# A fused attention and mixture-of-experts kernel on eight cores: late constants loaded on their own, six raw weight buffers, and small work moved between engines

## The chip, the cores and the metric

The kernel runs on the 8 cores of one Trainium2 chip. The 32 batches of 64 rows are split into 4 batches per core, and no core talks to another. A core has TensorE (PE; its weight loads are listed as PEld), VectorE (DVE), ScalarE (ACT), GpSimd (POOL) and SyncE (SP), which here only issues DMAs. The metric is the time on the device in microseconds (us) of the slowest core, as the median of several runs.

## The reference, cut to what matters

```python
def reference(x, ctx_2048, g_xattn, g_ffn, Wq, bq, Wk, bk, Wv, bv, Wo, bo, Wg, W1, W2, W3):
    # attention: q from x, k and v from ctx, 8 heads of 8 channels, rotary positions on q and k
    x = x + tanh(g_xattn[0]) * xattn(layernorm(x), ctx_2048, Wq, bq, Wk, bk, Wv, bv, Wo, bo)
    # 8 experts of 176 units, the best 2 of each row weighted by a softmax over their two scores
    x = x + tanh(g_ffn[0]) * ffn(layernorm(x), Wg, W1, W2, W3)
    return x
```

x and ctx are 32 x 64 x 256 in float32; the sequence is the last axis (256), the channels are the 64 rows. In ffn every expert is computed for every row: silu of the first up product times the second, weighted, then the down product.

## The kernel before, in words

A core takes its 4 batches as 2 pairs of 128 rows. One pair's attention is 4 groups of 4 heads, so there are 8 groups, numbered 0 to 7; groups 0 to 3 belong to pair 0. Every engine runs a list of instructions written out by hand, and semaphores tie them together; the order in the code is the order on the engine.

**The start.** SP loads, in this order, pair 0's input (x and ctx), the projection weights wp, the table of constants tab, pair 1's input, and four pieces of raw up weights. TensorE projects keys and queries of pair 0 into PSUM (st_bank), VectorE turns them by the rotary tables in tab (lines 716 to 721). Products in float32r are made of a rounded part and a remainder: ScalarE rounds (kq_hi, lines 639 and 645), and GpSimd or VectorE subtracts (kq_lo, lines 1005 and 725). For pair 1 ScalarE copies the projections with bias into rot_a and rot_b (lines 554, 555), and GpSimd turns, rounds and splits them by itself (lines 963 to 969). ScalarE also builds the selection matrices sel_r from tab (line 625) and the rows of ones in the masked keys kM (line 617). V is projected from a weight that lies in tab (line 292), into pv_bank, and VectorE copies it into vE, which GpSimd has cleared.

**The loop over groups.** For group n TensorE stacks keys and queries by selection products (lines 311, 321), ScalarE copies the stack to kqS (line 565), and SP moves the four head parts from kqS into kM, three buffers, by four DMAs of 24 rows (line 245; group 0 is masked by engines instead). TensorE makes scores (line 336), VectorE takes their row maxima (line 755), TensorE adds these to the stacked queries (line 346), ScalarE copies that to qM (line 578), once a group; TensorE makes the turned scores (line 360), ScalarE takes exponentials (line 584), and TensorE weighs V (line 374). For every second group VectorE normalises the result (lines 764 to 775; line 771 scales the heads). In turn n of the loop TensorE works on the scores of groups n and n + 1, the turned scores of group n - 1 and the stack of group n + 2.

**Weights.** GpSimd rounds (line 977) and splits (line 981) 8 pieces of up weights and 4 of down weights, each 128 x 704 elements or a little more, from a ring of RAW = 4 raw buffers w_raw. SP loads a piece when a buffer's last piece has been split. The SP queue is a list too: a load that waits for a buffer holds back the moves behind it, and a move that waits for scores holds back the loads behind it. A move of group n into kM waits until the turned scores of group n - 3 have used the buffer.

**The rest.** After the loop come the second normalisation, the gate, the up products (line 396), tanh and the products of the two halves on VectorE, and the down products (line 443).

Of the kernel before, what the change touches and what calls it, by code (L numbers as in the profile page):

```python
# [29 lines left out]
E, HID = 8, 176  # L30
# [26 lines left out]
A_IOTA = A_ID + P  # L57
A_WO = A_IOTA + E
A_GATES = A_WO + C + 1
A_WV = A_GATES + 2  # L60
A_ALL = A_WV + P


LOAD = 2 * CW
RAW = 4
# [21 lines left out]
def build(nc, xc_in, w_proj, table, w_up, w_down, out):  # L87
    xc_d = xc_in.rearrange("(n b) c t -> n (b c) t", b=2)
    o_d = out.rearrange("(n b) c t -> n (b c) t", b=2)
    with ExitStack() as stack:  # L90
# [11 lines left out]
        xt, ct = xc[:, :, 0, :], xc[:, :, 1, :]  # L102
        wp = sb("wp", [P, 4, P])
        tab = sb("tab", [P, A_ALL])
        cosT, sinT = tab[:, A_COS:A_COS + T], tab[:, A_SIN:A_SIN + T]
        bias = [tab[:, A_BIAS + i:A_BIAS + i + 1] for i in range(5)]
        ident, iota8 = tab[:, A_ID:A_ID + P], tab[:, A_IOTA:A_IOTA + E]
        wo, gts, wv = tab[:, A_WO:A_WO + C + 1], tab[:, A_GATES:A_GATES + 2], tab[:, A_WV:A_WV + P]
# [53 lines left out]
        wp_in, tab_in = sem("wp_in"), sem("tab_in")  # L162
# [13 lines left out]
        k_hi0, k_rest, q_hi0 = sem("k_hi0"), sem("k_rest"), sem("q_hi0")  # L176
        rope_copied, v_copied = sem("rope_copied"), sem("v_copied")
# [20 lines left out]
        GATE = 12  # L198
        ROPE_K, ROPE_Q, ROPE_1 = 3, 6, 10
# [26 lines left out]
        def _(sp):  # L226
# [3 lines left out]
            sp.dma_start(xc[:, 1].rearrange("p i t -> p (i t)"), xc_d[1]).then_inc(x_in[1], 16)  # L230

# [14 lines left out]

            for i in range(RAW):
                load_up(i)
            mask_k(1)
            mask_k(2)  # L250
            mask_k(3)
            load_up(RAW)
            mask_k(4)
            load_up(RAW + 1)
            mask_k(5)
            load_up(RAW + 2)
            load_up(RAW + 3)
            mask_k(6)
            mask_k(7)
            for i in range(DN_LOADS):  # L260
                sp.wait_ge(up_split, 1 + UP_LOADS + i - RAW)
                sp.dma_start(load_raw(UP_LOADS + i), dn_piece(w_down, i)).then_inc(dn_in[i], 16)
# [6 lines left out]
        def _(pe):  # L269
# [19 lines left out]
            def project_v(p):  # L289
                pe.wait_ge(tab_in, 16)  # L290
                for s in range(TC):
                    mm = pe.matmul(pv_bank[:, p * T + s * P:p * T + (s + 1) * P], ct[:, p, s * P:(s + 1) * P], wv,
                                   start=True, stop=True)
                mm.then_inc(v_proj, 1)


            def stack_k(n):
# [6 lines left out]
                elif n == GPP:  # L304
                    pe.wait_ge(rope[1], ROPE_1)
# [19 lines left out]
            def score(n, h):  # L325

                if n == 0:
                    pe.wait_ge((k_masked, k_masked_d)[h // 2], h % 2 + 1)
# [127 lines left out]
            project_v(0)  # L456
            warm(WARM_K)
            stack_k(0)
            project_v(1)
# [89 lines left out]
        def _(act):  # L549
            def copy_rope(i):  # L550
# [3 lines left out]
                nc.scalar.activation(rot_a[:, 1, i, :], src[:, 0:T], ACT.Identity, bias=bias[2 * i]).then_inc(rope_copied, 1)  # L554
                nc.scalar.activation(rot_b[:, 1, i, :], src[:, T:2 * T], ACT.Identity, bias=bias[2 * i + 1]).then_inc(rope_copied, 1)
# [40 lines left out]
            def tanh(m):  # L596
                act.wait_ge(u_done, m + 1)
                if m < 2:
                    act.wait_ge(rope[1], ROPE_1)
# [36 lines left out]
            nc.scalar.activation(tg[:], gts[:], ACT.Tanh).then_inc(tanh_g, 1)  # L636
            ones(1, (k_zeroed, 2), 0)
            act.wait_ge(rope[0], ROPE_K)
            nc.scalar.activation(kq_hi[:, 0, 0, :], rot_a[:, 0, 0, :], ACT.Identity).then_inc(k_hi0, 1)
            ones(1, (k_zeroed, 2), 1)  # L640
            ones(1, (k_zeroed, 2), 2)
            act.wait_ge(tanh_g, 1)
            nc.scalar.activation(tgh[:], tg[:, 1:2], ACT.Identity, scale=0.5).then_inc(tanh_g, 1)
            act.wait_ge(rope[0], ROPE_Q)
            nc.scalar.activation(kq_hi[:, 0, 1, :], rot_a[:, 0, 1, :], ACT.Identity).then_inc(q_hi0, 1)
            mask_k(0, 0)
            mask_k(0, 1)
            copy_q(0)
            ones(1, (k_zeroed, 2), 3)
            copy_kq(1)  # L650
            copy_rope(0)
            copy_rope(1)
            copy_kq(2)


            copy_qm(0)
            for n in range(1, GROUPS - 1):
                expo(n - 1, 0)
                expo(n - 1, 1)
                if n + 2 < GROUPS:  # L660
# [37 lines left out]
        def _(dve):  # L698
# [13 lines left out]
            def rotate():  # L712
# [10 lines left out]
                def lo(i):  # L723
                    dve.wait_ge(q_hi0, 1)
                    nc.vector.tensor_tensor(kq_lo[:, 0, i, :], rot_a[:, 0, i, :], kq_hi[:, 0, i, :].bitcast(F32),
                                            ALU.subtract).then_inc(rope[0], 1)
# [6 lines left out]
                add(1, 5)  # L733
                norm_stats(1)
                lo(1)
# [8 lines left out]
            def copy_v(p):  # L744
                dve.wait_ge(v_proj, p + 1)
                dve.wait_ge(v_ones, 2)
# [122 lines left out]
            mask_k(0, 2)  # L869
# [76 lines left out]
        def _(pool):  # L946
# [5 lines left out]

            def norm_x(p):
# [4 lines left out]
            def rotate(i):  # L958

                a, b, hi, lo = (t[:, 1, i, :] for t in (rot_a, rot_b, kq_hi, kq_lo))  # L960
# [3 lines left out]
                pool.wait_ge(rope[1], 5 * i + 2)  # L964
                nc.gpsimd.tensor_tensor(a, a, b, ALU.add).then_inc(rope[1], 1)  # L965
                pool.wait_ge(rope[1], 5 * i + 3)
                nc.gpsimd.tensor_scalar(hi, a, 1.0, 0.0, ALU.mult, ALU.add).then_inc(rope[1], 1)
                pool.wait_ge(rope[1], 5 * i + 4)
                nc.gpsimd.tensor_tensor(lo, a, hi.bitcast(F32), ALU.subtract).then_inc(rope[1], 1)
# [28 lines left out]
            pool.wait_ge(x_normed[0], 1)  # L998
            nc.gpsimd.memset(vE[:], 0.0).then_inc(v_ones, 1)
            pool.wait_ge(v_ones, 1)  # L1000
# [96 lines left out]
```

## Time and profile before

| | us |
|---|---|
| median of 3 runs (83.93 to 84.34) | 84.3 |
| the profiled execution | 83.76 |
| its span on the slowest core, core 1 (the others 78.8 to 81.5) | 81.9 |
| TensorE busy in it | 71.8 (88%) |
| VectorE | 58.6 (72%) |
| GpSimd | 47.1 (58%) |
| ScalarE | 43.5 (53%) |

The span runs from a core's first instruction to its last; 1.9 us of the execution lie around it. The granted clock of TensorE is full on all cores. The chain of waits follows the work that ended last back from the end, at each step to what released it; a link that is a DMA counts from its issue to its landing. In a timeline a row gives the start, the time, the engine, the line, and, in brackets, how long the engine had been idle before and for what; rows of equal neighbours are merged ("x4"). The times of matmuls overlap, so their sum is more than the time that passed.

### The profile page before, as it was taken

Reading aid. Unit: us, or ns where it says so; the run is one execution under the profiler, and the core shown is the slowest. Engines: PE = TensorE matmul, PEld = TensorE weight load, DVE = VectorE, ACT = ScalarE, POOL = GpSimd, SP = SyncE. Lnnn points to the kernel's source line nnn. Section 1 sums busy time; section 2 is a strip of 40 time slices with the busy share of each in tenths; the row PEclk is TensorE's granted clock in tenths of the full one; section 3 lists DMA queues with packets and bytes.
Section 4 is the critical chain, followed back from the end, with each engine's and each line's share of the span. In section 5 each row is a group of like instructions: output and inputs, shape, how many; then the busy total and the mean of one; then the engine's idle time right before and its main releaser. Section 6 shows DMA issues by size and latency. Waiting matters only on the chain.

```text
span 81.9 us, 1645 instructions; the slowest of 8 cores (78.8 to 81.9 us)
## 1 busy us (share of the span) xinstructions
PE 71.8 (88%) x540; PEld 57.8 (71%) x540; DVE 58.6 (72%) x140; ACT 43.5 (53%) x93; POOL 47.1 (58%) x56
## 2 busy tenths in 40 slices
PE   4996497977999999994897999999989999999970
PEld 1353485866869695964664567967969999999960
DVE  5372988967686679961999963779997888388520
ACT  6970989277978778771843764542134222135200
POOL 7637338799999999999990428006589900000000
PEclk9999999999999999999999999999999999999999
DMA  0798980000113434391015940000000000001001
GB/s 5 243 195 234 308 302 18 24 25 24 32 30 46 180 67 170 70 288 62 12 36 140 399 165 12 0 0 0 0 0 0 8 0 0 0 0 64 0 0 64
DMA packets 3607, 6.60 MB, mean 81 GB/s; under 512 B 624, under 2 KB 1552, under 8 KB 3600
## 3 DMA queue, kind: packets, MB, share of 16 engines
q1 hardware_dynamic: 3600, 6.51, 26.5%
q8 instruction: 4, 0.07, 0.4%
q14 instruction: 3, 0.02, 0.1%
HBM read 5.55 MB, written 0.26 MB: 71 GB/s over the span
## 4 chain that ended last, share of the span: by engine, by line
PE 39%; POOL 21%; DMA 14%; DVE 13%; issue 4%; ACT 3%; SPq 2%; DVEq 0%; POOLq 0%
DMA xc<-in_xc_dram 9%; POOL wup_lo L981 8%; PE s_bank L396 7%; PE stk_bank L396 6%; DMA kM<-kqS 5%; PE pv_bank L443 5%; PE aux L443 5%; PE pv_bank L374 4%; POOL wup_hi L977 4%; PE st_bank L360 3%; DVE oT L771 2%; PE st_bank L433 2%; DVE h L845 2%; DVE mpl L755 2%; POOL rot_a L965 2%
## 5 line engine op out<-in xcount | busy, mean ns | idle before, releaser
L755 DVE TENSOR_REDUCE mpl<-s_bank 128x2 fp32r<-128x512 f32 x32 | 20.7, 681 | 7.3 <-PE s_bank L336 7.0
L584 ACT ACTIVATE probs<-st_bank 128x512 f32<-128x512 f32 x32 | 18.5, 598 | 9.1 <-PE st_bank L360 8.3
L336 PE MATMUL s_bank<-kM,kqS 128*128 128x256 f32 x64 | 13.8, 299 | 2.2 <-DMA kM<-kqS 1.0
L981 POOL TENSOR_TENSOR wup_lo<-w_raw,wup_hi 128x704 fp32r<-128x704 f32 (+1 forms) x8 | 13.7, 1710 | 0.7
L360 PE MATMUL st_bank<-qM,kM 128*128 128x256 f32 x64 | 13.3, 290 | 0.8 <-ACT qM L578 0.7
L336 PEld LDWEIGHTS s_bank<-kM,kqS 128*128 128x128 f32 x64 | 9.6, 189 | 3.4 <-issue 2.1
L360 PEld LDWEIGHTS st_bank<-qM,kM 128*128 128x128 f32 x64 | 9.9, 189 | 1.8 <-ACT qM L578 1.1
L374 PE MATMUL pv_bank<-probs,vE 128*32 128x256 f32 x128 | 8.6, 385 | 0.0
L990 POOL TENSOR_TENSOR wdn_lo<-w_raw,wdn_hi 128x704 fp32r<-128x704 f32 x4 | 6.8, 1700 | 1.7 <-DVE oT L771 1.5
L986 POOL TENSOR_SCALAR wdn_hi<-w_raw 128x704 fp32r<-128x704 f32 x4 | 3.1, 779 | 7.9 <-DVE oT L771 5.0
L609 ACT ACTIVATE hT_hi<-st_bank 128x512 fp32r<-128x512 f32 (+1 forms) x6 | 3.4, 562 | 7.0 <-PE st_bank L433 6.9
L977 POOL TENSOR_SCALAR wup_hi<-w_raw 128x704 fp32r<-128x704 f32 (+1 forms) x8 | 6.3, 789 | 0.0
L273 PE MATMUL s_bank<-zeros_b 128*128 128x512 bf16 x12 | 5.2, 568 | 1.2 <-DVE zeros_b L860 1.2
L374 PEld LDWEIGHTS pv_bank<-probs,vE 128*32 128x32 f32 x128 | 3.3, 109 | 2.5 <-ACT probs L584 0.2
L617 ACT ACTIVATE kM<-kM 32x256 fp32r<-32x256 f32 x12 | 5.0, 412 | 0.3
L602 ACT ACTIVATE rot_a<-s_bank 128x352 f32<-128x352 f32 x4 | 1.9, 462 | 5.5 <-PE s_bank L396 5.5
L853 DVE TENSOR_TENSOR hT_lo<-st_bank,hT_hi 128x512 fp32r<-128x512 f32 (+1 forms) x6 | 3.8, 639 | 1.2 <-ACT hT_hi L609 1.2
L396 PE MATMUL s_bank<-wup_hi,xT_hi 128*128 128x352 f32 (+1 forms) x16 | 4.2, 342 | 0.0
L396 PE MATMUL stk_bank<-wup_hi,xT_hi 128*128 128x352 f32 x16 | 4.1, 339 | 0.0
L396 PE MATMUL s_bank<-wup_hi,xT_lo 128*128 128x352 f32 (+1 forms) x16 | 3.9, 324 | 0.0
L396 PE MATMUL s_bank<-wup_lo,xT_hi 128*128 128x352 f32 (+1 forms) x16 | 3.9, 324 | 0.0
L396 PE MATMUL stk_bank<-wup_lo,xT_hi 128*128 128x352 f32 x16 | 3.9, 324 | 0.0
(141 smaller groups left out, 166.3 us busy)
## 6 DMA issues: line engine op xcount, KB each, us to landing
w_raw<-in_w_up_dram SPq DMA_DIRECT2D x6, 352.0 KB, 4.5
w_raw<-in_w_down_dram SPq DMA_DIRECT2D x4, 352.0 KB, 4.6
w_raw<-in_w_up_dram SPq DMA_DIRECT2D x2, 356.0 KB, 8.6
kM<-kqS SPq DMA_DIRECT2D x28, 24.0 KB
xc<-in_xc_dram SPq DMA_DIRECT2D x2, 256.0 KB, 5.4
tab<-in_table_dram SPq DMA_DIRECT2D x1, 424.0 KB, 6.5
wp<-in_w_proj_dram SPq DMA_DIRECT2D x1, 256.0 KB, 3.7
out_dram<-res SPq DMA_DIRECT2D x2, 128.0 KB, 1.7
```

The lines of the kernel that those rows point to most:

```text
L273: pe.matmul(to[:], zeros_b[:, 0:P], zeros_b[:], start=True, stop=True)
L336: mm = pe.matmul(s_bank[h % 2][:, t * T:(t + 1) * T], kqS[:, n % 2, 0, t * P:(t + 1) * P], kM[:, n % KBUF, h, :], start=True, stop=True)
L360: mm = pe.matmul(st_bank[h % 2][:, s * T:(s + 1) * T], kM[:, n % KBUF, h, s * P:(s + 1) * P], qM[:, n % 2, :], start=True, stop=True)
L374: mm = pe.matmul(pv_bank[Q * j:Q * j + Q, 0:T], vE[:, p, s, e, b * GH + j, :], probs[:, n % 2, j, s, :], start=(e == 0 and s == 0), stop=( ...
L396: mm = pe.matmul(to, a[i](k), b[j](k), start=(first and n == 0 and k == 0), stop=(last and n == 2 and k == KD - 1))
L443: mm = pe.matmul(y_bank[p][:, 0:T], a[:, j % HBUF, i * P:(i + 1) * P], w[:, b0 + i, :], start=(b0 + i == 0 and m == 0), stop=(b0 + i == FC ...
L584: nc.scalar.activation(probs[:, n % 2, h, :, :].rearrange("p s t -> p (s t)"), st_bank[h % 2][:], ACT.Exp, scale=SCALE).then_inc(exp_done, 1)
L617: nc.scalar.activation(kM[rows, buf, j, :], kM[rows, buf, (j + 1) % GH, :].bitcast(F32), ACT.Identity, bias=1.0).then_inc(k_ones, 1)
L755: nc.vector.tensor_reduce(mpl[:, n % 2, :, Q * h + MROW:Q * h + MROW + 1].rearrange("p t o -> p (t o)"), s_bank[h % 2][:].rearrange("p (t ...
L977: nc.gpsimd.tensor_scalar(up_piece(wup_hi, i), load_raw(i), 1.0, 0.0, ALU.mult, ALU.add).then_inc(up_rounded, 1)
L981: nc.gpsimd.tensor_tensor(up_piece(wup_lo, i), load_raw(i), up_piece(wup_hi, i).bitcast(F32), ALU.subtract).then_inc(up_split, 1)
L990: nc.gpsimd.tensor_tensor(dn_piece(wdn_lo, i), load_raw(UP_LOADS + i), dn_piece(wdn_hi, i).bitcast(F32), ALU.subtract).then_inc(dn_split, 1)
```

## The change

- The table tab is cut in two. The first keeps the rotary tables, the biases and the identity (645 columns instead of 848); a second, tab_l (203 columns: V's weight, the expert numbers, the output weight, the gates), is loaded by a fifth DMA behind pair 1's input. Who needs it waits for late_in.
- RAW goes from 4 to 6. Four up pieces are still loaded at the start; then every group's moves are followed by one load, up or down, and three down loads stand behind the last moves.
- On ScalarE the four fills of ones for kM's second buffer stand ahead of K's rounding; masks of group 0, the copy of group 1's stack and the rope copies of pair 1 stand in another order; the two roundings of pair 1 are ScalarE's now (round_kq), one behind the first qM copy, one inside the first turn of the loop.
- VectorE makes both remainders of pair 0, ahead of pair 1's statistics, and masks one head part of group 0, no longer two.
- GpSimd clears vE in two halves, the first ahead of pair 0's inverse root and the second behind K's rope sum, and splits pair 1's keys and queries after both rotations.
- On TensorE V of pair 1 is projected right behind V of pair 0, and the stack of group 2 comes ahead of the projection of pair 1's queries.

The diff, without the table's packing on the host and the renamed waits:

```diff
-RAW = 4
+RAW = 6
...
             sp.dma_start(tab[:], table).then_inc(tab_in, 16)
             sp.dma_start(xc[:, 1].rearrange("p i t -> p (i t)"), xc_d[1]).then_inc(x_in[1], 16)
+            sp.dma_start(tab_l[:], late).then_inc(late_in, 16)
...
+            def load_down(i):
+                sp.wait_ge(up_split, 1 + UP_LOADS + i - RAW)
+                sp.dma_start(load_raw(UP_LOADS + i), dn_piece(w_down, i)).then_inc(dn_in[i], 16)
+
+            for i in range(UP_EARLY):
                 load_up(i)
             mask_k(1)
...
+            for n in range(2, GROUPS):
+                mask_k(n)
+                i = UP_EARLY + n - 2
+                if i < UP_LOADS:
+                    load_up(i)
+                else:
+                    load_down(i - UP_LOADS)
+            for i in range(UP_EARLY + GROUPS - 2 - UP_LOADS, DN_LOADS):
+                load_down(i)
...
             project_k(1, aux)
             project_v(0)
+            project_v(1)
             warm(WARM_K)
             stack_k(0)
-            project_v(1)
...
             score(0, 3)
+            stack_k(2)
+            stack_q(2)
             for r in range(2):
                 project_q(1, st_bank[0], r)
-            stack_k(2)
-            stack_q(2)
...
+            def round_kq(i):
+                act.wait_ge(rope[1], 3 * i + 3)
+                nc.scalar.activation(kq_hi[:, 1, i, :], rot_a[:, 1, i, :], ACT.Identity).then_inc(hi_rounded, 1)
...
+                lo(0)
+                lo(1)
                 norm_stats(1)
-                lo(1)
                 norm_moments(1)
...
-            mask_k(0, 2)
             mask_k(0, 3)
...
+            def clear_v(p):
+                nc.gpsimd.memset(vE[:, p], 0.0).then_inc(v_ones, 1)
+                pool.wait_ge(v_ones, 2 * p + 1)
+                for e in range(2):
+                    ones = nc.gpsimd.memset(vE[:, p, :, e, :, DEN + e:DEN + e + 1].rearrange("p s h o -> p s (h o)"), 1.0)
+                ones.then_inc(v_ones, 1)
...
+            clear_v(0)
             pool.wait_ge(pool_consts, 1)
             inverse_root(0, ln1, root1, mv, veps, rstd)
...
+            pool.wait_ge(rope[0], ROPE_K)
+            clear_v(1)
             inverse_root(1, ln1, root1, mv, veps, rstd)
             norm_x(1)
-            pool.wait_ge(tab_in, 16)
-            for i in range(2):
-                rotate(i)
+            rotate(0)
+            rotate(1)
+            lo(0)
+            lo(1)
```

The order on SP, from the moves of groups 1 to 3 (x12) to the down loads, before:

```order
L245 DMA kM<-kqS 24x256 x12
L235 DMA w_raw<-in_w_up_dram 128x704
L245 DMA kM<-kqS 24x256 x4
L235 DMA w_raw<-in_w_up_dram 128x704
L245 DMA kM<-kqS 24x256 x4
L235 DMA w_raw<-in_w_up_dram 128x704 x2
L245 DMA kM<-kqS 24x256 x8
L262 DMA w_raw<-in_w_down_dram 128x704 x4
```

The pair of loads ahead of group 6's moves is gone in the changed kernel, and from group 3 on every group's moves have one load ahead. The same place on SP now, from the moves of groups 1 and 2 (x8):

```order
L249 DMA kM<-kqS 24x256 x8
L239 DMA w_raw<-in_w_up_dram 128x704
L249 DMA kM<-kqS 24x256 x4
L239 DMA w_raw<-in_w_up_dram 128x704
L249 DMA kM<-kqS 24x256 x4
L239 DMA w_raw<-in_w_up_dram 128x704
L249 DMA kM<-kqS 24x256 x4
L239 DMA w_raw<-in_w_up_dram 128x704
L249 DMA kM<-kqS 24x256 x4
L253 DMA w_raw<-in_w_down_dram 128x704
L249 DMA kM<-kqS 24x256 x4
L253 DMA w_raw<-in_w_down_dram 128x704 x3
```

Each load stands behind the moves of one group and ahead of those of the next. On ScalarE, from the table's landing to the copy of group 1's stack (kqS, 128x512), before:

```order
L625 ACTIVATE sel_r<-tab 128x2x16x8 x2
L625 ACTIVATE sel_r<-tab 128x32x8
L636 ACTIVATE tg<-tab 128x2
L617 ACTIVATE kM<-kM 32x256
L639 ACTIVATE kq_hi<-rot_a 128x256
L617 ACTIVATE kM<-kM 32x256 x2
L643 ACTIVATE tgh<-tg 128x1
L645 ACTIVATE kq_hi<-rot_a 128x256
L571 ACTIVATE kM<-st_bank 24x256 x2
L559 ACTIVATE kqS<-stk_bank 128x256
L617 ACTIVATE kM<-kM 32x256
L565 ACTIVATE kqS<-stk_bank 128x512
```

The fills of ones (kM from kM) are spread around the two roundings of pair 0 (kq_hi). The same place on ScalarE now:

```order
L633 ACTIVATE sel_r<-tab 128x2x16x8 x2
L633 ACTIVATE sel_r<-tab 128x32x8
L625 ACTIVATE kM<-kM 32x256 x4
L647 ACTIVATE kq_hi<-rot_a 128x256
L649 ACTIVATE tg<-tab_l 128x2
L651 ACTIVATE kq_hi<-rot_a 128x256
L558 ACTIVATE rot_a<-aux,tab 128x256
L579 ACTIVATE kM<-st_bank 24x256
L567 ACTIVATE kqS<-stk_bank 128x256
L579 ACTIVATE kM<-st_bank 24x256 x2
L573 ACTIVATE kqS<-stk_bank 128x512
```

All four fills now stand ahead of both roundings, a rope copy (rot_a) and a third mask came in. On ScalarE at the head of the loop, from the rope copies of pair 1's queries, before:

```order
L554 ACTIVATE rot_a<-st_bank,tab 128x256
L555 ACTIVATE rot_b<-st_bank,tab 128x256
L565 ACTIVATE kqS<-aux 128x512
L578 ACTIVATE qM<-stk_bank 128x256
L584 ACTIVATE probs<-st_bank 128x512 x2
L565 ACTIVATE kqS<-stk_bank 128x512
L584 ACTIVATE probs<-st_bank 128x512
L578 ACTIVATE qM<-stk_bank 128x256
```

There the exponentials (probs) stand next to each other. The same place on ScalarE now, with the copy of group 2's stack ahead:

```order
L573 ACTIVATE kqS<-aux 128x512
L558 ACTIVATE rot_a<-st_bank,tab 128x256
L558 ACTIVATE rot_b<-st_bank,tab 128x256
L586 ACTIVATE qM<-stk_bank 128x256
L563 ACTIVATE kq_hi<-rot_a 128x256
L592 ACTIVATE probs<-st_bank 128x512 x2
L563 ACTIVATE kq_hi<-rot_a 128x256
L573 ACTIVATE kqS<-stk_bank 128x512
L592 ACTIVATE probs<-st_bank 128x512
L586 ACTIVATE qM<-stk_bank 128x256
```

The two roundings of pair 1 (kq_hi) stand between the first qM copy and the copy of group 3's stack.

## Rows read from the trace of the kernel before

**Rows 1.** The cores: span of each and its granted clock
```profile
core 1: 81.9 us, clock 1.000
...
core 5: 81.5 us, clock 1.000
```

**Rows 2.** Chain of waits on core 1: start, us, what
```profile
33.72 4.34 DMA kM<-kqS
```

**Rows 3.** Timeline of TensorE, core 1: start, us, engine, line, operation
```profile
9.31 1.13 PE L278 MATMUL aux<-xc,wp 128*128 128x256 f32 x4 [1.52 <-DMA xc<-in_xc_dram]
...
21.59 0.40 PE L360 MATMUL st_bank<-qM,kM 128*128 128x256 f32 x2
...
28.67 0.45 PE L336 MATMUL s_bank<-kM,kqS 128*128 128x256 f32 x2
...
38.11 0.50 PE L336 MATMUL s_bank<-kM,kqS 128*128 128x256 f32 x2 [1.04 <-DMA kM<-kqS]
```

**Rows 4.** Timeline of SP, core 1: loads of up weights and moves
```profile
24.63 0.56 SPq L235 DMA_DIRECT2D w_raw<-in_w_up_dram  x1
...
25.59 3.02 SPq L245 DMA_DIRECT2D kM<-kqS  x4
...
32.60 1.02 SPq L235 DMA_DIRECT2D w_raw<-in_w_up_dram  x2
```

**Rows 5.** Timeline of ScalarE, core 1: the last three qM copies
```profile
37.11 0.38 ACT L578 ACTIVATE qM<-aux 128x256 fp32r<-128x256 f32 x1 [0.35 <-PE aux L346]
...
42.54 0.38 ACT L578 ACTIVATE qM<-stk_bank 128x256 fp32r<-128x256 f32 x1 [0.77 <-PE stk_bank L346]
...
47.63 0.38 ACT L578 ACTIVATE qM<-stk_bank 128x256 fp32r<-128x256 f32 x1 [0.80 <-PE stk_bank L346]
```

**Rows 6.** Timeline of ScalarE, core 5: the sixth and seventh qM copy
```profile
37.38 0.38 ACT L578 ACTIVATE qM<-aux 128x256 fp32r<-128x256 f32 x1 [0.35 <-PE aux L346]
...
42.52 0.39 ACT L578 ACTIVATE qM<-stk_bank 128x256 fp32r<-128x256 f32 x1 [0.77 <-PE stk_bank L346]
```

**Rows 7.** Timeline of ScalarE, core 2: the last three qM copies
```profile
35.85 0.38 ACT L578 ACTIVATE qM<-aux 128x256 fp32r<-128x256 f32 x1 [0.35 <-PE aux L346]
...
40.13 0.38 ACT L578 ACTIVATE qM<-stk_bank 128x256 fp32r<-128x256 f32 x1 [0.77 <-PE stk_bank L346]
...
44.53 0.38 ACT L578 ACTIVATE qM<-stk_bank 128x256 fp32r<-128x256 f32 x1 [0.77 <-PE stk_bank L346]
```

**Rows 8.** Timeline of VectorE, core 1: line 771, three of four
```profile
32.05 1.14 DVE L771 TENSOR_TENSOR oT<-oT,rden 128x128 f32<-128x128 f32 x1
...
41.54 1.79 DVE L771 TENSOR_TENSOR oT<-oT,rden 128x128 f32<-128x128 f32 x1
...
48.88 0.29 DVE L771 TENSOR_TENSOR oT<-oT,rden 128x128 f32<-128x128 f32 x1
```

**Rows 9.** Timeline of GpSimd, core 1: first rounding, last split
```profile
21.84 0.79 POOL L977 TENSOR_SCALAR wup_hi<-w_raw 128x712 fp32r<-128x712 f32 x1
...
41.49 1.69 POOL L981 TENSOR_TENSOR wup_lo<-w_raw,wup_hi 128x704 fp32r<-128x704 f32 x1
```

**Rows 10.** Timeline of ScalarE, core 1: the start and the first turn
```profile
8.12 1.03 ACT L625 ACTIVATE sel_r<-tab 128x256 fp32r<-128x256 f32 x3 [2.41 <-DMA tab<-in_table_dram]
...
9.15 0.40 ACT L617 ACTIVATE kM<-kM 32x256 fp32r<-32x256 f32 x1
...
11.03 0.42 ACT L645 ACTIVATE kq_hi<-rot_a 128x256 fp32r<-128x256 f32 x1
...
17.51 0.39 ACT L578 ACTIVATE qM<-stk_bank 128x256 fp32r<-128x256 f32 x1
...
19.94 0.59 ACT L565 ACTIVATE kqS<-stk_bank 128x512 fp32r<-128x512 f32 x1
...
21.03 0.39 ACT L578 ACTIVATE qM<-stk_bank 128x256 fp32r<-128x256 f32 x1
```

**Rows 11.** The page: rate of transfers in 40 slices of the span
```profile
GB/s 5 243 195 234 308 302 18 24 25 24 32 30 46 180 67 170 70 288 62 12 36 140 399 165 12 0 0 0 0 0 0 8 0 0 0 0 64 0 0 64
```

More of the change, by code:

```diff
@@ L56 @@
 A_ID = A_BIAS + 5
[L57 to L61, printed above, removed]
+A_ALL = A_ID + P
+L_WV = 0
+L_IOTA = L_WV + P
+L_WO = L_IOTA + E
+L_GATES = L_WO + C + 1
+L_ALL = L_GATES + 2
 LOAD = 2 * CW
-RAW = 4
+RAW = 6
 UP_LOADS, DN_LOADS = NCH * KD, FCH * T // LOAD
@@ L84, in rope_tables, with build @@
     return np.concatenate([cos, sin], axis=1).astype(np.float32)
-def build(nc, xc_in, w_proj, table, w_up, w_down, out):
+def build(nc, xc_in, w_proj, table, late, w_up, w_down, out):
     xc_d = xc_in.rearrange("(n b) c t -> n (b c) t", b=2)
@@ L304, in stack_k @@
                 elif n == GPP:
-                    pe.wait_ge(rope[1], ROPE_1)
+                    pe.wait_ge(lo_split, 2)
                 if n >= STK:
@@ L598, in tanh @@
                 if m < 2:
-                    act.wait_ge(rope[1], ROPE_1)
+                    act.wait_ge(lo_split, 2)
                 else:
@@ L635, in _ @@
             select(2, slice(1, 3))
-            nc.scalar.activation(tg[:], gts[:], ACT.Tanh).then_inc(tanh_g, 1)
-            ones(1, (k_zeroed, 2), 0)
+            for j in range(GH):
+                ones(1, (k_zeroed, 2), j)
             act.wait_ge(rope[0], ROPE_K)
             nc.scalar.activation(kq_hi[:, 0, 0, :], rot_a[:, 0, 0, :], ACT.Identity).then_inc(k_hi0, 1)
-            ones(1, (k_zeroed, 2), 1)
-            ones(1, (k_zeroed, 2), 2)
+            act.wait_ge(late_in, 16)
+            nc.scalar.activation(tg[:], gts[:], ACT.Tanh).then_inc(tanh_g, 1)
+            act.wait_ge(rope[0], ROPE_Q)
+            nc.scalar.activation(kq_hi[:, 0, 1, :], rot_a[:, 0, 1, :], ACT.Identity).then_inc(q_hi0, 1)
+            copy_rope(0, 0)
+            mask_k(0, 0)
+            copy_q(0)
+            mask_k(0, 1)
+            mask_k(0, 2)
+            copy_kq(1)
+            copy_rope(0, 1)
             act.wait_ge(tanh_g, 1)
             nc.scalar.activation(tgh[:], tg[:, 1:2], ACT.Identity, scale=0.5).then_inc(tanh_g, 1)
[L644 to L652, printed above, removed]
             copy_kq(2)
+            copy_rope(1, 0)
+            copy_rope(1, 1)
             copy_qm(0)
+            round_kq(0)
             for n in range(1, GROUPS - 1):
@@ L659, in _ @@
                 expo(n - 1, 1)
+                if n == 1:
+                    round_kq(1)
                 if n + 2 < GROUPS:
@@ L958, in rotate @@
             def rotate(i):
-                a, b, hi, lo = (t[:, 1, i, :] for t in (rot_a, rot_b, kq_hi, kq_lo))
+                a, b = rot_a[:, 1, i, :], rot_b[:, 1, i, :]
                 pool.wait_ge(rope_copied, 2 * i + 2)
@@ L1062 @@
     iota = _np.broadcast_to(_np.arange(E, dtype=_np.float32)[None, :], (P, E))
-    table = _np.concatenate([rope_tables(), biases, _np.eye(P, dtype=_np.float32), iota, w_o, gates, w_proj[:, 4]], axis=1)
-    w_proj = w_proj[:, 0:4]
+    table = _np.concatenate([rope_tables(), biases, _np.eye(P, dtype=_np.float32)], axis=1)
+    late = _np.concatenate([w_proj[:, 4], iota, w_o, gates], axis=1)
     ups = [a["L0_ffn_W" + n].reshape(E * HID, KD, P) for n in "12"]
@@ L1075 @@
     xc = _np.concatenate([a["x"], a["ctx_2048"]], axis=2)
-    given = {"xc": xc, "w_proj": w_proj, "table": table, "w_up": w_up, "w_down": w_down}
+    given = {"xc": xc, "w_proj": w_proj[:, 0:4], "table": table, "late": late, "w_up": w_up, "w_down": w_down}
     nc = _bacc.Bacc("TRN2", target_bir_lowering=False, num_devices=CORES)
```

62 lines of the change are left out of this document (20 added, 42 removed).

## The prediction, made before the changed kernel ran

> **What bounds the kernel now.** I read the cores first, then the chain of waits, then ScalarE's copies of qM, one per group, as a clock for the loop, and last the four engines around the places that the change touches. The time is that of the slowest core, and two cores set it, core 1 (81.9 us) and core 5 (81.5) [rows 1]. In the chain of core 1 one link is neither compute nor a first load: a move of masked keys, issued at 33.72, lands after 4.34 us [rows 2]. TensorE had then been idle for 1.04 us at the first score of group 6 [rows 3]. The SP rows tell why: two loads of raw up weights were issued at 32.60, just ahead of that move, while the move of group 4 had a single load ahead of it (24.63, then the move at 25.59) [rows 4], and TensorE took its result at 28.67 without a wait [rows 3]. So a move behind one load is there within 28.67 - 25.59 = 3.08 us, and one behind two needs 4.34.
>
> The qM copies give the price. From the sixth to the seventh core 1 takes 42.54 - 37.11 = 5.43 us [rows 5], core 5 takes 42.52 - 37.38 = 5.14 [rows 6], and core 2, whose list of waits has none for a move, takes 40.13 - 35.85 = 4.28 [rows 7]. The stall is worth 1.15 us on core 1 and 0.86 on core 5. In the next group core 1 takes 47.63 - 42.54 = 5.09 and core 2 44.53 - 40.13 = 4.40: another 0.69. VectorE shows its cause: the scaling of the heads, line 771, takes 0.29 us when alone (48.88) and 1.79 at 41.54 [rows 8], when GpSimd's last split of the up weights had begun at 41.49 for 1.69 [rows 9]. It ends as the split does. At 32.05, under an earlier split, the same line takes 1.14.
>
> **Part by part: the loads.** With six raw buffers the loads of pieces 4 and 5 need no buffer back, and each load now stands alone between two moves, right behind the moves of one group and about a period ahead of the next. Group 6's moves have one load ahead of them, no longer two. By the 3.08 us above I count the stall as gone: -1.15 on core 1, -0.86 on core 5. The bounds are zero (the wait stays) and these. The price is that the moves of groups 3 and 7, which had no load right ahead, now have one; by the same 3.08 that is nothing, with little to spare, and a rival below takes it up. The three down loads behind the last moves stay where they were in effect, and the first comes earlier; no one waits for it in the loop, so it counts zero.
>
> **The first loads.** The first table shrinks from 848 to 645 columns, 102 KB less of 424. The first 8.12 us bring that table, and pair 1's input is there at 9.31 [rows 10, 3]. In the slices of 2 us from 4 to 10 us the core moved 195 to 308 GB/s [rows 11], so 102 KB are worth some 0.4 us (an estimate from these figures, 0.33 to 0.53): the table at about 7.7, pair 1 at 8.9, and the late constants, with which the same bytes have been moved as before with pair 1, near 9.3. Their first user on TensorE is V's projection, behind pair 1's key projection (1.13 us from 8.9, so 10.0): 0.7 us to spare. Bounds: 0 to -0.5.
>
> **What ScalarE makes of it.** From the table's landing ScalarE is a queue in itself. Before, it ran three selections (1.03 us from 8.12), the gates' tanh, one fill of ones (9.15, 0.40), K's rounding and more, and rounded Q at 11.03, 2.91 after the table [rows 10]. Now all four fills stand before K's rounding: 1.03 + 4 x 0.40 + 0.42 (K, as the row at 11.03) + 0.2 (the tanh of two elements, between nothing and a fill's 0.40) = 3.3, so Q's rounding begins 3.3 after the table, at 7.7 + 3.3 = 11.0. That is where it was. VectorE's remainders, now both its own, wait for these two roundings, so K's stack on TensorE ends a little later and Q's at the same time; what GpSimd gives up there (one remainder) or does in halves (clearing V) was not on the path. Behind that, ScalarE has the two rope copies of pair 1's keys spread around the masks, and between the projection of pair 1's queries and the first qM copy it still has two copies. I take the first qM copy at 17.5 as before [rows 10], plus 0.1: bounds -0.5 (the table's 0.4 kept and some) to +0.5 (no earlier table).
>
> **The first turn of the loop.** Two roundings move from GpSimd to ScalarE. The first stands behind the first qM copy, in the gap before the first exponential, which needs scores that TensorE makes from that copy: zero. The second stands between the second exponential and the copy of stack 3 (19.94) [rows 10]. It needs 0.42, as the rounding at 11.03, and pushes the second qM copy from 21.03 to about 21.45, done at 21.84. TensorE used it at 21.59 [rows 3] and now starts near 21.85: +0.26 on every core; TensorE is busy for all of the next two turns, so I do not give it back. Bounds 0 to 0.42.
>
> **GpSimd.** It loses two roundings but waits for the second one from ScalarE; its splits, which began at 21.84 [rows 9], begin about 0.3 earlier. Against a loop that is 0.3 later this moves the splits some 0.6 ahead of VectorE's line 771. The first collision (1.14) shrinks by about half a us, of which I count 0.2 as felt, since the row maxima behind it feed TensorE; the second, on core 1 alone, goes, because without the stall the line comes before the last split: -0.69 there.
>
> **The sum.** Core 1: 81.9 - 1.15 - 0.69 - 0.2 + 0.26 + 0.1 = 80.2. Core 5: 81.5 - 0.86 - 0.2 + 0.26 + 0.1 = 80.8, now the slowest. The span falls by 1.1, the profiled execution's 83.76 to 82.7. The median of the runs is 84.3, 0.5 above that execution, and I take the difference off the median: **83.2 us**.
>
> **The rivals.** First, **the collision on every core**. If the splits run ahead of the loop by more than some 1.2 us (twice what I work out), line 771 in group 6 falls into the last split everywhere, as on core 1 now, and 0.69 comes back: 84.3 - 1.1 + 0.69 = 83.9. For it speaks that two roundings leave GpSimd ahead of the splits; against it that it still waits for the rounding on ScalarE's queue. The Trainium skill's page "SBUF — State Buffer", section "Who interferes with whom", says that a VectorE instruction with two inputs in SBUF waits out a GpSimd instruction that reads SBUF, for all of its length, and not one that only writes. By that rule the collision costs up to a whole split, and the clearing of V costs VectorE's rope sums nothing; the trace agrees on the former, 1.79 against 0.29.
>
> Second, **slower: a load ahead of every move**. Five groups of moves, 3 to 7, now follow a load closely. It decides at 3.08 us: a move that lands in 3.5 makes TensorE wait 0.4 in each of five groups, 2.0 us in sum, and the time is 83.2 + 2.0 = 85.2. For it speaks that 3.08 is only an upper bound without knowledge of the slack, and that all eight cores load at the same time; against it that the move at 25.59 came 0.96 after its load, and that now the loads go out right behind the moves before, so the lead is not shorter.
>
> Third, **the late constants come late**. Against it stands that pair 1's input came only 9.31 - 8.12 = 1.2 us behind a table four times as large as the late constants; for it, that they are short rows behind four other loads and ahead of four large ones. Should they land twice as long behind pair 1, at 8.9 + 2.4 = 11.3, V's projection, which could run at 10.0, would wait 1.3 us in front of the first stack on TensorE; with 0.4 of slack, since that stack waits for K's remainder, the start would be 0.9 later: 84.1.
>
> Fourth, **the start without a gain**: the table lands when it did, ScalarE's longer queue is then felt in full, +0.4 on every core: 83.6 to 83.8. That the change does not do what it says is excluded for the loads, whose order shows it.
>
> **How the numbers follow.** Forecast 0.58, collision 0.12, load ahead of moves 0.13, late constants 0.07, start without gain 0.10. A measurement of this kernel tells about 0.5% from no change, 0.42 us: 83.9 to 84.7 is the same. The forecast and the fourth rival lie below 83.9, though the latter barely, so I give faster 0.65, same 0.22, slower 0.13. The range takes the forecast with a start 0.6 shorter, no cost in the first turn and the first collision gone for good (another 0.3): 83.2 - 0.6 - 0.26 - 0.3 = 82.0. On the other side it takes the collision (83.9) with a start without a gain (0.4) and 0.3 of the stall left: 84.6.
>
> **What would show it.** Right: no wait of TensorE for moves over 0.2 us in any group; sixth to seventh qM copy at 4.3 on all cores; line 771 under 0.6 us in group 6; second qM copy about 0.3 later against the first than 21.03 - 17.51 = 3.52; splits beginning about 4 us behind the first qM copy; Q's rounding 3.3 us behind the selections' start. Wrong: waits for moves in groups 3, 4, 5 or 7, line 771 at 1.7 us on most cores, or TensorE waiting for the late constants.

## The result, and the profile after

| | us | ratio to before, same chip |
|---|---|---|
| predicted | 83.2 (82.0 to 84.6) | |
| kernel before, beside the first row below | 84.07 (83.93 to 84.34) | |
| changed kernel, first measurement | 81.94 (81.74 to 84.08) | 0.971 [0.967, 0.976] |
| second, second set below (before: 83.62) | 81.81 | 0.980 [0.975, 0.986] |
| third, third set (before: 83.67) | 81.64 | 0.974 [0.969, 0.978] |

Faster, as forecast, but by 2.0 to 2.9% where 1.3% was forecast, and just below the range. The rows are of the second measurement's profiled execution, 81.71 us, since in the first one core 5 ran its start at a lower clock; means over executions below leave out those that were disturbed. The cores are now close together (the other five 78.6 to 79.5); before, they went from 78.8 to 81.9 [rows 1]:

```profile
core 1: 79.5 us, clock 1.000
...
core 3: 79.9 us, clock 1.000
...
core 5: 79.5 us, clock 0.997
```

Core 3, now the slowest, on ScalarE (as [rows 10] and [rows 5]): the start and the first turn, then qM copies four to eight.

```profile
7.60 1.03 ACT L633 ACTIVATE sel_r<-tab 128x256 fp32r<-128x256 f32 x3 [1.88 <-DMA tab<-in_table_dram]
8.54 1.71 ACT L625 ACTIVATE kM<-kM 32x256 fp32r<-32x256 f32 x4
...
10.70 0.40 ACT L651 ACTIVATE kq_hi<-rot_a 128x256 fp32r<-128x256 f32 x1
...
17.22 0.39 ACT L586 ACTIVATE qM<-stk_bank 128x256 fp32r<-128x256 f32 x1
...
20.96 0.39 ACT L586 ACTIVATE qM<-stk_bank 128x256 fp32r<-128x256 f32 x1
...
28.56 0.38 ACT L586 ACTIVATE qM<-stk_bank 128x256 fp32r<-128x256 f32 x1 [0.32 <-PE stk_bank L350]
...
33.22 0.39 ACT L586 ACTIVATE qM<-stk_bank 128x256 fp32r<-128x256 f32 x1 [0.46 <-PE stk_bank L350]
...
37.08 0.38 ACT L586 ACTIVATE qM<-aux 128x256 fp32r<-128x256 f32 x1 [0.34 <-PE aux L350]
...
41.25 0.39 ACT L586 ACTIVATE qM<-stk_bank 128x256 fp32r<-128x256 f32 x1 [0.77 <-PE stk_bank L350]
...
45.65 0.39 ACT L586 ACTIVATE qM<-stk_bank 128x256 fp32r<-128x256 f32 x1 [0.77 <-PE stk_bank L350]
```

From the sixth copy to the seventh it takes 41.25 - 37.08 = 4.17 us, then 4.40: the stall (5.43 and 5.14 before) is gone, and on all eight cores, 4.17 to 4.18. What is new stands between the fourth and fifth copy: 4.66, where the loads alone (below) give 4.18. (From here on a turn is the time from one qM copy to the next: turn 6 held the stall, and turn 4 is the one that needs group 4's moves.) SP of the same core (as [rows 4]) and two first scores on TensorE (as [rows 3]), of groups 4 and 6:

```profile
24.36 0.56 SPq L239 DMA_DIRECT2D w_raw<-in_w_up_dram  x1
25.29 3.02 SPq L249 DMA_DIRECT2D kM<-kqS  x4
...
32.67 0.56 SPq L239 DMA_DIRECT2D w_raw<-in_w_up_dram  x1
33.79 3.03 SPq L249 DMA_DIRECT2D kM<-kqS  x4
36.86 0.56 SPq L253 DMA_DIRECT2D w_raw<-in_w_down_dram  x1
```

```profile
28.79 0.50 PE L340 MATMUL s_bank<-kM,kqS 128*128 128x256 f32 x2 [0.26 <-DMA kM<-kqS]
...
36.88 0.45 PE L340 MATMUL s_bank<-kM,kqS 128*128 128x256 f32 x2
```

Group 6's score, which had stood for 1.04 us [rows 3], waits for nothing. Group 4's waits for a move issued at 25.29 that came 3.5 us later, with one load 0.93 ahead of it; this link stands in the core's chain of waits (as [rows 2]):

```profile
25.29 3.46 DMA kM<-kqS
```

Over the eight cores turn 4 takes 4.17 to 4.66 us; on three of them it is 4.17 or 4.18.

VectorE's scaling of the heads (line 785, which was 771) and the GpSimd rows beside it, as [rows 8, 9]:

```profile
32.22 0.87 DVE L785 TENSOR_TENSOR oT<-oT,rden 128x128 f32<-128x128 f32 x1
40.26 0.45 DVE L785 TENSOR_TENSOR oT<-oT,rden 128x128 f32<-128x128 f32 x1
```

```profile
21.10 0.79 POOL L998 TENSOR_SCALAR wup_hi<-w_raw 128x712 fp32r<-128x712 f32 x1
...
32.18 0.78 POOL L998 TENSOR_SCALAR wup_hi<-w_raw 128x704 fp32r<-128x704 f32 x1
...
39.79 0.78 POOL L998 TENSOR_SCALAR wup_hi<-w_raw 128x704 fp32r<-128x704 f32 x1
```

On this core the line now meets a rounding of 0.78 us and no longer a split of 1.7, and ends 0.13 and 0.14 us behind it (32.22 + 0.87 = 33.09 against 32.18 + 0.78 = 32.96; 40.71 against 40.57). On other cores it still begins under a split, but near the split's end. GpSimd and VectorE of core 1:

```profile
30.44 1.69 POOL L1002 TENSOR_TENSOR wup_lo<-w_raw,wup_hi 128x704 fp32r<-128x704 f32 x1
```

```profile
31.84 0.45 DVE L785 TENSOR_TENSOR oT<-oT,rden 128x128 f32<-128x128 f32 x1
```

Over all cores the line takes 0.43 to 0.90 us the first time (1.13 to 1.17 before) and 0.28 to 0.87 the second, in group 6.

The page's rate of transfers (as [rows 11]): the pair of loads in one slice (288) is gone, five peaks of 172 to 198 GB/s stand evenly apart, and of the down loads behind the last moves, three now and four before, the tail is gone (20 behind the 383, where 165 stood behind the 399).

```profile
GB/s 4 284 156 279 282 291 41 12 36 25 56 182 60 172 47 187 37 191 35 198 32 138 383 20 12 0 0 0 0 0 0 8 0 0 0 0 66 0 0 66
```

### The profile page after: what moved, and what is told of

Same layout as the page of the kernel before. It is cut to its first block, busy times and chain, and to the rows that moved or that the text cites. A ratio compares the mean times of both kernels' runs of the same rounds, so it can differ in the third digit from the quotient of the medians.

```text
span 82.3 us, 1647 instructions; the slowest of 8 cores (79.0 to 82.3 us)
## 1 busy us (share of the span) xinstructions
PE 72.5 (88%) x540; PEld 59.1 (72%) x540; DVE 57.1 (69%) x140; ACT 44.3 (54%) x96; POOL 45.6 (55%) x56
## 4 chain that ended last, share of the span: by engine, by line
PE 63%; DMA 14%; DVE 12%; issue 4%; ACT 2%; SPq 2%; DVEq 0%
DMA xc<-in_xc_dram 9%; PE pv_bank L378 9%; PE s_bank L340 8%; PE st_bank L364 7%; PE s_bank L400 7%; PE stk_bank L400 6%; PE pv_bank L447 5%; PE aux L447 5%; DMA kM<-kqS 4%; DVE mpl L769 4%; PE st_bank L437 2%; DVE h L859 2%; PE pv_bank L296 2%; PE stk_bank L350 2%; DVE oT L778 2%
## 5 line engine op out<-in xcount | busy, mean ns | idle before, releaser
L967 POOL MEMSET vE<- 128x1024 f32 x2 | 1.9, 951 | 4.0 <-DVE rot_a L734 4.0
L400 PE MATMUL stk_bank<-wup_hi,xT_lo 128*128 128x352 f32 x16 | 3.9, 323 | 0.0
```

The source lines that it names most:

```text
L400: mm = pe.matmul(to, a[i](k), b[j](k), start=(first and n == 0 and k == 0), stop=(last and n == 2 and k == KD - 1))
```

## Experiments: the loads

The theory: the order of the loads makes nearly all of the difference, by the stall at group 6. The rivals: the new start and the work moved between engines carry it; or the new order of the loads brings a cost that eats the gain. The first set shares a kernel before of 83.68 us; the changed kernel was not in it, and its ratios are those of the table above.

**The loads alone.** The kernel before with the changed SP list and ring, all else as it was:

```diff
-RAW = 4
+RAW = 6
...
-            load_up(RAW)
-            mask_k(4)
...
+            for n in range(2, GROUPS):
+                mask_k(n)
...
+                    load_up(i)
+                else:
+                    load_down(i - UP_LOADS)
```

> The kernel before with six raw buffers and the changed order of loads on SP, and nothing else of the change. Theory A (the loads make the gain: the stall at group 6's moves, up to 1.15 us on a core; the collision of line 771 with the last split, 0.69 on the late cores; and the first down load, whose late landing held GpSimd's rounding in front of the second normalisation and put the first up product 0.24 to 0.38 us later on four of eight cores): ratio 0.972 to 0.980, first up product 2.44 us behind the last qM copy on every core, sixth to seventh qM copy 4.2 to 4.3. Theory B (the reordered small work shortens the start and the loop, the loads give the 1.1 us of the prediction at most): ratio 0.985 to 0.99.

Measured: 82.0 us, ratio 0.979 [0.972, 0.986]. Turns of 3.52, 4.0, 3.84, 4.18, 4.0, 4.17 and 4.40 us, alike on all cores within 0.05. So the loads by themselves bring about 2%, which the changed kernel's 0.971 to 0.980 cannot be told from.

**Everything but the loads.** The changed kernel with the old list and ring:

```diff
-RAW = 6
+RAW = 4
...
+            load_up(RAW + 2)
+            load_up(RAW + 3)
+            mask_k(6)
+            mask_k(7)
+            for i in range(DN_LOADS):
```

> The changed kernel with four raw buffers and the old order of loads. Theory A: no gain, ratio 0.995 to 1.005; stall at group 6 of 0.4 to 1.2 us on most cores and the first up product up to 0.4 us late on some. Theory B: ratio 0.985 to 0.99. If GpSimd's lead matters, the last split starts earlier against line 771 than before and the collision is on more cores.

Measured: 83.67, ratio 0.998 [0.994, 1.002]: no change. The stall is back (4.29 to 5.39), and line 785 takes 1.2 to 1.8 us in group 6 on five cores of eight, where only core 1 had it before. The rows of core 0, GpSimd and VectorE:

```profile
40.30 1.69 POOL L1002 TENSOR_TENSOR wup_lo<-w_raw,wup_hi 128x704 fp32r<-128x704 f32 x1
```

```profile
40.33 1.82 DVE L785 TENSOR_TENSOR oT<-oT,rden 128x128 f32<-128x128 f32 x1
```

GpSimd is earlier by the two roundings, the loop late by the stall, and the two meet. So the mechanism of the prediction's first rival is real, but only where the stall remains. The rule of the Trainium skill on the page "SBUF — State Buffer", section "Who interferes with whom", that a VectorE instruction with two inputs in SBUF contends with a GpSimd instruction that reads SBUF, and that the one that issues second is blocked for the whole of the other, agrees with these rows: VectorE, second each time, ended 0.13 us behind a rounding's end above, and at 42.15 against 40.30 + 1.69 = 41.99 here.

**One load moved.** The kernel before, where the last load of up weights goes behind group 6's moves:

```diff
             load_up(RAW + 2)
-            load_up(RAW + 3)
             mask_k(6)
+            load_up(RAW + 3)
             mask_k(7)
```

> The kernel before with four buffers and one line moved: the last up load goes behind group 6's moves, no longer in front of them with another. Theory A: the stall at group 6 goes (sixth to seventh qM copy 4.3 us on all cores, no wait of TensorE for a move over 0.3) and the collision with it, the late first down load stays: ratio 0.978 to 0.985. If two loads are not the cause of the late move, the stall stays and the ratio is 1.0.

Measured: 82.84, ratio 0.988 [0.980, 0.995]. Turn 6 takes 4.17 to 4.18 us on every core, and line 771 in it 0.55. Core 5, which had lost 0.86 us there, on SP and at group 6's first score on TensorE:

```profile
31.79 0.56 SPq L235 DMA_DIRECT2D w_raw<-in_w_up_dram  x1
32.89 3.03 SPq L245 DMA_DIRECT2D kM<-kqS  x4
35.96 0.56 SPq L235 DMA_DIRECT2D w_raw<-in_w_up_dram  x1
```

```profile
36.20 0.45 PE L336 MATMUL s_bank<-kM,kqS 128*128 128x256 f32 x2
```

One load is ahead of the moves, the other behind them, and the score waits for nothing. One line thus takes the whole stall away, and with it the collision. But the loads alone were at 82.0: something else in their order is worth the rest. The way from the last qM copy to the first up product shows it: 2.44 us on all cores with the loads alone, 2.43 to 2.79 here, 2.68 to 2.82 on cores 3, 5, 6 and 7 before.

**The first down load.** In the changed kernel it stands ahead of group 7's moves. Undone:

```diff
-                else:
-                    load_down(i - UP_LOADS)
-            for i in range(UP_EARLY + GROUPS - 2 - UP_LOADS, DN_LOADS):
+            for i in range(DN_LOADS):
                 load_down(i)
```

> The changed kernel with all four down loads behind group 7's moves, so that the first lands as late as before; the moves of group 7 have no load ahead. If that landing is what held the second normalisation, the first up product comes 2.7 to 2.8 us behind the last qM copy on some cores, no longer 2.44, and the time is 0.2 to 0.4 us above the changed kernel (ratio 0.974 to 0.977). If it is nothing, as the prediction had it, 0.971 as the changed kernel.

Measured: 82.51, ratio 0.982 [0.974, 0.990]; the changed kernel's intervals overlap this one, so the time alone does not decide. The stall stays away, and that way is 2.70 to 2.86 us on cores 3 to 6 and 3.20 on core 1. Alone in the kernel before (third set, kernel before 83.67):

```diff
             mask_k(6)
+            load_down(0)
             mask_k(7)
-            for i in range(DN_LOADS):
+            for i in range(1, DN_LOADS):
+                load_down(i)
```

> The kernel before with one edit: the first down load stands ahead of group 7's moves, where four down loads stood behind them. The stall at group 6's moves stays (up to 5.4 us for that turn). Theory that the late first down load holds up the first up product, by GpSimd's rounding of it in front of the normalisation: 2.44 us from the last qM copy to the first up product on all cores, where the kernel before has 2.68 to 2.82 on four of them; GpSimd's first rounding of down weights begins before 43 us on all cores; time 0 to 0.4 us less, ratio 0.995 to 1.0, since the latest core (with the collision) had none of this loss. Rival, the prediction's count of zero: the 2.68 to 2.82 stay, as they come from the stall or from the engines behind the loop, and the ratio is 1.000.

Measured: 83.41, ratio 0.9955 [0.992, 0.999], with 2.43 to 2.44 us on all cores and the stall still there (turn 6 of 4.36 to 4.89 us in the profiled execution, which has no core as late there as cores 1 and 5 were before). The cause can be read in the chain of waits of the kernel before, on core 5 (the prediction had read core 1's):

```profile
33.92 4.13 DMA kM<-kqS
...
41.95 3.76 DMA w_raw<-in_w_down_dram
45.78 0.78 POOL wdn_hi L986
46.95 0.58 POOL rstd L951
```

The down load stood behind eight moves and landed at 45.7. GpSimd's rounding of it stands in its list ahead of the inverse root of the second normalisation, which TensorE's transpose and the first up product need. The same link, a down load of 3.72 to 3.87 us, stands in the chains of cores 3, 5, 6 and 7, the four with the longer way, and of no other core. With the load moved, GpSimd of core 5:

```profile
42.11 0.78 POOL L991 TENSOR_SCALAR wdn_hi<-w_raw 128x704 fp32r<-128x704 f32 x1
43.72 0.23 POOL L954 TENSOR_SCALAR veps<-mv 128x1 f32<-128x1 f32 x1 [0.83 <-DVE mv L792]
```

The rounding is done at 42.9, and GpSimd waits for the statistics, not they for it. The stall (0.84 us for one line moved) and the down load (0.26) make 1.1 of the 1.7 that the loads alone bring. The spans of all cores say where the rest lies. On their mean the one load moved brings 0.80 (80.58 to 79.78), the down load 0.26 (80.55 to 80.29) and the loads alone 0.97 (80.58 to 79.61): the two parts leave nothing over. The rest is in how far the slowest core lies above that mean: 1.3 us before, 1.0 with the one load moved, 1.1 with the down load moved and 0.4 with the loads alone. That a core with both delays is the slowest would explain it; with intervals of half a per cent and more that isn't shown.

## Experiments: the start, the roundings, and the best version

The second set has a kernel before of 83.62 us, the third of 83.67; both hold the changed kernel itself.

> The changed kernel as it is, beside the others of this set: ratio 0.971 again (0.967 to 0.976), 9.6 us from the first selection to the first qM copy, sixth to seventh qM copy 4.2, first up product 2.44 us behind the last qM copy on every core.

> The changed kernel itself beside the ones above on the same chip. Ratio to the kernel before 0.971 to 0.980, as measured so far. If both edits gain, it is the slowest of the three variants by 0.3 to 0.5%; if they gain nothing, all three agree within 0.2%.

Measured: 81.81, 0.980 [0.975, 0.986], and 81.64, 0.974 [0.969, 0.978].

**The second rounding back on GpSimd.**

```diff
-                if n == 1:
-                    round_kq(1)
...
             rotate(1)
             lo(0)
+            pool.wait_ge(rope[1], 6)
+            nc.gpsimd.tensor_scalar(kq_hi[:, 1, 1, :], rot_a[:, 1, 1, :], 1.0, 0.0, ALU.mult, ALU.add).then_inc(hi_rounded, 1)
             lo(1)
```

> The changed kernel with the second rounding of pair 1 back on GpSimd. If that rounding is what lengthens the first turn on ScalarE, the first turn takes 3.52 us again, not 3.74; if the second turn then takes 3.99 again, not 3.77, the 0.22 is no cost at all. Ratio 0.971 either way, since GpSimd's 0.4 later splits stay clear of line 771 without the stall; with a cost that lasts 0.968.

Measured: 81.52, ratio 0.977 [0.972, 0.982], against 0.980 for the changed kernel: no difference that can be told. The first turn takes 3.51 us, not 3.74, the second 4.07, not 3.77: 7.58 against 7.51. What the rounding takes on ScalarE in one turn it returns in the next. Who sets the second turn is seen where TensorE loads the weights of group 4's stack, the first of pair 1 (core 3; GpSimd's last remainder first):

```profile
20.53 0.73 POOL L987 TENSOR_TENSOR kq_lo<-rot_a,kq_hi 128x256 fp32r<-128x256 f32 x1
```

```profile
21.31 0.19 PEld L315 LDWEIGHTS stk_bank<-kq_hi,sel_r 128*128 128x128 f32 x1 [0.21 <-POOL kq_lo L987]
```

The remainder is there at 21.26, 4.42 us behind the first qM copy (16.84), and the stack starts with it. In the kernel before it was the same: remainder from 21.14 for 0.74, so 4.37 behind the copy at 17.51 [rows 10], stack at 21.93. From core 1 of the changed kernel, with its first copy at 17.14, GpSimd:

```profile
19.52 1.42 POOL L989 TENSOR_TENSOR kq_lo<-rot_a,kq_hi 128x256 fp32r<-128x256 f32 x2
```

The remainders are there at 20.94, 3.80 behind the copy, and TensorE waits for none of them. The rows of before, core 1, for the same place:

```profile
21.14 0.74 POOL L969 TENSOR_TENSOR kq_lo<-rot_a,kq_hi 128x256 fp32r<-128x256 f32 x1
```

```profile
21.93 0.39 PE L311 MATMUL stk_bank<-kq_hi,sel_r 128*128 128x256 f32 x1
```

In the run with the second rounding on GpSimd turn 4 is 4.17 to 4.18 on all cores, not up to 4.66.

**The fills ahead of the selections**, which depend on the table while the fills do not:

```diff
+            for j in range(GH):
+                ones(1, (k_zeroed, 2), j)
             select(0, slice(0, 3, 2))
...
-            for j in range(GH):
-                ones(1, (k_zeroed, 2), j)
```

> The changed kernel with the four fills of ones ahead of the selections, in the 2 us in which ScalarE waits for the table. If ScalarE's queue sets the start, as the prediction's step has it (Q's rounding 3.3 us behind the selections' start), the first qM copy comes 9.1 to 9.2 us behind the first selection instead of 9.62, and the time is 0.4 us less than the changed kernel: ratio 0.966. If TensorE (V's two projections ahead of the first stack) or VectorE sets it, it stays at 9.5 to 9.6 and the ratio at 0.971.

> The changed kernel with the fills alone ahead of the selections, measured beside the one above on the same chip. Expected again: the start 0.5 us shorter behind the selections than in the changed kernel, group 4's turn 4.2 to 4.9 us on several cores, ratio to the kernel before 0.975 to 0.978. If its earlier 0.9755 was the chip's luck, it is at the changed kernel's 0.980.

Measured: 81.38, 0.976 [0.971, 0.980], and 81.46, 0.972 [0.967, 0.976]; the changed kernel beside them 81.81 and 81.64. On core 0 of the first, ScalarE:

```profile
4.86 2.60 ACT L625 ACTIVATE kM<-kM 32x256 fp32r<-32x256 f32 x6
7.49 1.03 ACT L633 ACTIVATE sel_r<-tab 128x256 fp32r<-128x256 f32 x3
...
16.60 0.39 ACT L586 ACTIVATE qM<-stk_bank 128x256 fp32r<-128x256 f32 x1
```

All fills are over at 4.86 + 2.60 = 7.46, and the selections follow at 7.49 without a wait for the table, as they do at 7.49 to 7.52 on six cores of eight in this run: there the fills, and no longer the table, let them begin. From there to the first qM copy it takes 9.11 us, against 17.22 - 7.60 = 9.62 in the changed kernel. On the mean of eight cores the first qM copy starts at 16.4 and 16.6 us in the two runs, against 16.8 and 17.0 in the changed kernel beside them. Of these 0.4 us the time keeps 0.2 to 0.4, about what the intervals can tell; the mean of all cores' spans falls by 0.39 us in the one set (79.29 to 78.90) and 0.38 in the other (79.35 to 78.97), so the gain is real on the cores.

**The fills in the kernel before, with the loads:** the loads-alone kernel with the four fills moved in the same way.

```diff
+            for j in range(GH):
+                ones(1, (k_zeroed, 2), j)
...
-            ones(1, (k_zeroed, 2), 0)
...
-            ones(1, (k_zeroed, 2), 3)
```

> The kernel before with the changed loads, as in loads_alone, and with the four fills ahead of the selections. VectorE's second rope sum, which waits out GpSimd's remainder of K, sets Q's rounding there, so I expect 9.3 us from the selection to the first qM copy, against 9.39, and a ratio of 0.975 to 0.979. If the fills between the roundings and behind the first copies cost the start, 9.0 and 0.972.

Measured: 81.93, ratio 0.981 [0.977, 0.986]. Its start is hardly shorter behind the selections (9.38 or 9.39 on six cores, as before, 9.30 and 9.18 on two): the small gain that was expected, 9.3, is missed on most cores, and the ratio lies just above the expected 0.975 to 0.979. Its second turn is 3.84, with both roundings on GpSimd and the last remainder 3.85 us behind the first qM copy, the first turn 3.52: again it is the remainder's time, not who rounds, that sets the second turn.

**Both edits in the changed kernel,** the fills first and the second rounding on GpSimd (the two diffs above together):

> The changed kernel with two edits together: the four fills of ones ahead of the selections on ScalarE, and pair 1's second rounding back on GpSimd. If the two effects seen one by one are independent: the first qM copy comes about 9.1 us behind the selections where the table is late (9.61 in the changed kernel), the first turn takes 3.52 us and the second 3.84 to 4.07, group 4's moves make no one wait (turn of 4.18 on every core, not 4.2 to 4.9), and the ratio to the kernel before is 0.970 to 0.976, 0.3 to 0.5% under the changed kernel. If the wait at group 4's moves comes from the earlier start and not from the rounding, that turn stays at 4.2 to 4.9 on most cores and the ratio is that of the fills alone, 0.975 to 0.978.

Measured: 81.24, ratio 0.971 [0.966, 0.975], the lowest time of all, 0.5% under the changed kernel beside it (81.64); the intervals overlap. Turn 4 is 4.17 to 4.18 on all cores here also. So its wait isn't a matter of the earlier start: it goes with the second rounding on ScalarE, and not with the order of the loads, since the run without the loads has it too (up to 4.73). How the rounding reaches a move that is issued 8.1 us behind the first qM copy in either kernel (25.29 - 17.22 = 8.07) is not settled; no run was made for it.

## Why the prediction fell short, step by step

The loop's stall went as worked out. Three steps failed, and each missed a gain: the first down load was counted as nothing and gave 0.28 us, the 0.26 of the first turn was not given back but came back, and the start was put at +0.1 and gave 0.23. What it said on core 5, its slowest, against what was measured (rows of before against turns that all cores now share; start as a mean over cores):

| step | said | measured |
|---|---|---|
| stall | -0.86 | 5.14 to 4.18: -0.96 |
| first collision | -0.2 | turn 5, 4.05 to 3.84: -0.21 |
| first turn | +0.26 | turns 1 and 2, 7.50 to 7.51: 0.0 |
| start | +0.1 | -0.23 |
| first down load | 0 | 2.72 to 2.44: -0.28 |
| moves of group 4 | 0 | 4.18 to 4.35 (mean of 8 cores): +0.17 |
| sum | -0.70 | -1.51 |

81.5 - 1.5 = 80.0 us, and the slowest core's mean is 79.9 over nine executions of the changed kernel, in the second and third set. That the sum comes out so well is partly luck, since the table mixes core 5's own stall with means over cores. From core 5 before to core 3 now the start gives 17.22 - 17.80 = -0.58 and turn 4 gives 4.66 - 4.18 = +0.48, each far from its mean in the table, and the two differences nearly cancel. On the mean of executions the slowest span falls by 1.6 us in the second set (81.6 to 80.0) and 2.0 in the third (81.8 to 79.8), not 1.1.

Two parts of the miss lie outside this table. The forecast took its 1.1 us off a median of three runs, 84.3; with the two more runs beside the changed kernel that median is 84.07, and 84.07 - 1.1 = 82.97, so 0.23 of the miss was in the starting point. And the time lies 1.9 us above the slowest span in every kernel with the whole table (1.90 to 1.92 on the mean of a set), but 1.8 (1.79 to 1.81) in every one with the table cut in two: 0.1 us that no step of the prediction had, and whose cause no run looks into.

- **The loads**: right on the stall. One load behind each group of moves removes it on every core, and the collision of core 1 goes with it. The moves of groups 3 and 7, which newly have a load ahead, make no one wait. Group 4's, which had one ahead before too, now do; the run without the new loads has that wait as well, and the loads alone have not.
- **The first down load: "no one waits for it in the loop, so it counts zero."** Failed. Nobody in the loop did, but behind the loop the first up product did, through GpSimd's list, on four cores of eight. Moved alone it is worth 0.26 us (0.1 to 0.7 by its interval).
- **The first turn: "TensorE is busy for all of the next two turns, so I do not give it back."** Failed. 0.22 us came, close to the 0.26 worked out, and 0.22 came back in the second turn, which had waited for the GpSimd remainder that the moved rounding had held up.
- **The start**: the table lands 0.45 us earlier, as said (the selections start at 7.65 on the mean of 32 cores with the whole table and at 7.20 on 40 with the short one). ScalarE's queue was put at 3.3 us to Q's rounding and is 3.1 (10.70 - 7.60), and the way from the selections to the first qM copy grew from 9.39 to 9.62 only. So half of the table's gain stayed; the prediction had charged 0.5 for the queue.
- **The range** ended at 82.0: it allowed for a shorter start and a first turn without a cost, but for no gain from the down load. With its 0.28 it would have ended at 81.7. With the starting point of 84.07 it would have ended near 81.8, so that 81.94 lies below it says less than that the gain is 1.5 to 2.2 times the forecast one.

The rivals: the collision on every core did not come, since it needs the stall; without the loads it came on five cores. The sign of being right that was named for it, line 771 (now 785) under 0.6 us in group 6, held on five cores of eight only. Waits for moves, a sign of being wrong, came in one group of five and cost 0.17 on the mean, not 0.4 in each: the 3.08 us were a bound from one move, and a move behind one load needed up to 3.5 here. The late constants made TensorE's weight load for V wait 0.2 to 0.3 us on two cores of eight. The start was not without a gain.

## What to carry to other kernels

Price a stall on every slow core, not on one: read the chain of each core that is near the slowest, since a queue that stands behind one wait delays all that it still has to issue, and another core's chain shows the next victim (here a weight load whose rounding stood ahead of a normalisation). When work moves between engines, look for what waits on the engine that gives it up, as well as on the one that takes it. And put work that needs no input into the time in which an engine waits for one.

## What was not expected of the hardware

A small move behind one load of 352 KB landed in at most 3.08 us in the kernel before and needed 3.46 in the changed one (3.77 on a core of the second run with the fills first), with the load 0.91 to 0.96 us ahead in all three; why is not known. And the cores scatter less once the stall and the late down load are gone: the slowest lies 1.1 to 1.3 us above the mean of the cores before (81.6 to 81.9 against 80.5 to 80.6) and 0.4 to 0.7 after (79.8 to 80.0 against 79.3 to 79.4), so taking away waits that hit some cores gave more than their mean.
